# Gathers two at a time on GpSimd, tile 0's top layers among tile 1's products, and VectorE's adds for units 3 to 8, in a field-interaction tower on eight cores

## The chip, the cores and the metric

One Trainium2 chip, eight cores, one program on all of them; each core takes 256 of the 2048 rows, as two tiles of 128. The metric is the device time of the slowest core in microseconds. Cores 0 to 3 are die 0, cores 4 to 7 die 1.

## The reference

```python
e = jnp.stack([tbl_0[ids[:, 0]], ..., tbl_39[ids[:, 39]]], axis=1)   # 2048 x 40 x 32
vi, vj = e[:, I, :], e[:, J, :]                  # all 780 pairs i < j of 40 fields
z = jnp.einsum('bke,kef,bkf->bk', vi, W, vj)     # W: 780 x 32 x 32
h = jnp.concatenate([z, dense_ctx], axis=1)      # 2048 x 796
h = jnp.maximum(h @ W_top1 + b_top1, 0.0)        # 512
h = jnp.maximum(h @ W_top2 + b_top2, 0.0)        # 256
y = h @ W_top3                                   # 2048 x 1
```

The tables have 1000 to 125000 rows of 32 floats.

## The kernel before

Everything is written out by hand, engine by engine, with semaphores; no scheduler moves anything. Weights, tables and fields are split into a high part in the reduced matmul format and a low part, the rest, so that the products keep fp32's precision.

**Fields.** The 40 fields stand in five groups of eight. Groups 0 and 1 (the "hot" ones, the tables of 1000 and 1250 rows) are never gathered: their tables lie in SBUF as 125 keys by 8 or 10 parts. TensorE spreads the keys of a tile (`spread_keys`), VectorE compares (`compare`), TensorE picks rows by a one-hot matmul (`pick_rows` 0 to 11), VectorE masks the right part (`mask_rows`), TensorE sums (`sum_quad`), the sum is split in high and low (`split_hot` on ScalarE and VectorE), and `hot_values` and `hot_places` bring it into two layouts: `vt` (rows on partitions, for the products) and `et` (fields on partitions, four fields by 32, for the matmuls). The tables' low parts are formed by VectorE (group 0) and by GpSimd (group 1, `table_low_of`).

**Gathers.** Groups 2, 3 and 4 come by indirect DMA on GpSimd's queue: six batches q = 0 to 5 (group 2 + q // 2, tile q % 2) of eight gathers, 128 rows of 128 bytes each, in two halves `gathers(q, half)` (L385). The first gather of a batch waits until the batch before has landed; from the third on also until the buffer `raw` is free. Each gather adds 16 to `gathered[q]` when it has landed. ScalarE takes a landed batch by `met_fields(q)` (into `vt`) and `split_high(q)`, VectorE by `split_low(q)`, TensorE transposes it (`sources`), ScalarE copies it into `et`.

**Weights.** W is held four times by 32 partitions. Six chunks are loaded (`chunk(c)` on SyncE), ScalarE forms the high part, VectorE (chunks 0 and 1) or GpSimd (chunks 2 to 5, `weights_low`) the low part, and SyncE copies both four times within SBUF (`copies_of(c)`, 16 DMAs of 128 KB). Slots of class k wait for `w_in[k]`. VectorE's first product of unit 1 also waits for `w_in[1]`, since its buffer held chunk 1.

**The stream.** 50 slots n, in units: a unit is a class k and a tile t, of four slots (one for the small class 6); `UNITS` gives their order. In a slot TensorE forms `a_ps` from `et` and W (`a_of`, L555), and VectorE multiplies it with `vt` into `prod` (`multiply`, L920, 128 x 1024). When a unit is done, TensorE sums its 32 groups of columns by 32 transposing matmuls (`sums_of`), or by 16 where VectorE or GpSimd have added its halves before (`POOL_ADDS`, `VECTOR_ADDS`), ScalarE copies the sum, and TensorE multiplies it with W_top1 (`top1`). Tables by slot number place all the rest: `MET_AT`, `SPLIT_AT`, `SOURCES_AT`, `WEIGHTS_AT`, `TOP1_AT`, `RELU1_AT`, `TOP2_AT`, `TOP3_AT`. Every engine walks the same slots in order, so a ScalarE step that waits in slot 18 holds back all that ScalarE has behind it.

**The tail.** Behind the last slots come the last sums, the last `top1`, and for each tile `relu1`, `top2`, `relu2`, `top3`, `result` and a DMA of 128 outputs.

The gather waits of before:

```python
if q and not half:
    pool.wait_ge(gathered[q - 1], 16 * GROUP)
for i in range(4 * half, 4 * half + 4):
    pool.indirect_dma_start(out=raw[:, q % RAWS, i, :], ...).then_inc(gathered[q], 16)
```

Of the kernel before, what the change touches and what calls it, by code (L numbers as in the profile page):

```python
# [13 lines left out]
P = 128  # L14
# [69 lines left out]
def column_of(s):  # L84
# [18 lines left out]
A_PS_ORDER = ([("rows", x) for x in range(10)] + [("places", 0)] + [("rows", x) for x in (10, 11)]  # L103
              + [("places", x) for x in (1, 2, 3)])
MET_AT = {2: 1, 12: 2, 18: 3, 30: 4, 38: 5}
SPLIT_AT = {2: 0, 6: 1, 14: 2, 20: 3, 33: 4, 44: 5}
SOURCES_AT = {4: (0, 0), 5: (0, 1), 7: (1, 0), 8: (1, 1), 16: (2, 0), 17: (2, 1), 22: (3, 0), 23: (3, 1),
              42: (4, 0), 43: (4, 1), 45: (5, 0), 46: (5, 1)}
WEIGHTS_AT = {4: 4, 17: 5}
TOP1_AT = [28, 29, 30, 31, 32, 33, 35, 37, 41, 45, 49, 51, 51, 52]  # L110
RELU1_AT = [51, 52]
TOP2_AT = [52, 53]
TOP3_AT = [53, 54]
LAST = 55


def sums_at(n):

    out = []
    for u, (k, t) in enumerate(UNITS):  # L120
        if k == SMALL:
            count, pieces, first = 8, 1, 1 + (1 - t)
# [21 lines left out]
def build(nc, ids, ids_hot, ids_row, tables, hot_tables, w, w_s, dense, w1, b1, w2, b2, w3, ident, consts, out):  # L144
    with ExitStack() as ctx:
# [42 lines left out]
        x_s = flat_zt[0:EMB, 0:S_WIDTH]  # L188

# [122 lines left out]
        def _(sp):  # L312
# [21 lines left out]

            sp.wait_ge(table_low_done[0], 2)
            chunk(2)
            chunk(3)
# [735 lines left out]
```

## Time and profile before

| what | us |
|---|---|
| median of 3 runs | 161.84 (159.59 to 162.64) |
| profiled execution, its own time | 159.83 |
| span of its slowest core (core 0) | 158.0 |
| spans of all cores | 158.0, 156.4, 154.2, 155.8, 147.8, 145.5, 146.1, 146.7 |

The span runs from the first to the last instruction of a core; what lies around it is in the execution's own time. In the rows below PE is TensorE, DVE VectorE, ACT ScalarE, POOL GpSimd, SP SyncE; a `q` behind the name is the engine's DMA issue.

### The profile page before, as it was taken

Reading aid. Unit: us, or ns where it says so; the run is one execution under the profiler, and the core shown is the slowest. Engines: PE = TensorE matmul, PEld = TensorE weight load, DVE = VectorE, ACT = ScalarE, POOL = GpSimd, SP = SyncE. Lnnn points to the kernel's source line nnn. Section 1 sums busy time; section 2 is a strip of 40 time slices with the busy share of each in tenths; the row PEclk is TensorE's granted clock in tenths of the full one; section 3 lists DMA queues with packets and bytes.
Section 4 is the critical chain, followed back from the end, with each engine's and each line's share of the span. In section 5 each row is a group of like instructions: output and inputs, shape, how many; then the busy total and the mean of one; then the engine's idle time right before and its main releaser. Section 6 shows DMA issues by size and latency. Waiting matters only on the chain.

```text
span 158.0 us, 2268 instructions; the slowest of 8 cores (145.5 to 158.0 us)
## 1 busy us (share of the span) xinstructions
PE 119.7 (76%) x880; PEld 110.5 (70%) x880; DVE 96.3 (61%) x104; ACT 42.5 (27%) x80; POOL 93.6 (59%) x70
## 2 busy tenths in 40 slices
PE   0372799229894587959999968498989997997984
PEld 0251699219793575958898957497989896986972
DVE  0886978127320129656897789949699986773000
ACT  3055705012410563603202513020202023300352
POOL 2773997795885001797270879888849989600000
PEclk9999999975899879999999999869999999999999
DMA  2899229999966996589977300876570000000000
GB/s 35 209 300 318 95 78 312 216 235 237 225 142 166 284 232 137 146 230 219 204 176 193 149 10 15 183 211 155 129 287 3 0 0 4 0 0 0 4 0 0
DMA packets 9279, 21.89 MB, mean 138 GB/s; under 512 B 3490, under 2 KB 4436, under 8 KB 9140
## 3 DMA queue, kind: packets, MB, share of 16 engines
q1 hardware_dynamic: 7444, 20.88, 50.6%
q0 software_dynamic: 1536, 0.79, 3.2%
q8 instruction: 7, 0.11, 0.3%
q10 hardware_dynamic: 288, 0.07, 0.2%
q14 instruction: 4, 0.03, 0.1%
HBM read 8.91 MB, written 0.00 MB: 56 GB/s over the span
## 4 chain that ended last, share of the span: by engine, by line
PE 41%; DVE 19%; issue 10%; another core or an unknown queue 10%; POOL 7%; ACT 6%; DMA 5%; ACTq 0%; DVEq 0%
PE z_ps L594 14%; PE a_ps L571 11%; DVE prod L950 9%; DMA top_w<-w_d 3%; POOL raw L397 3%; POOL prod L413 3%; PE o_ps L614 3%; PE h_ps L614 3%; DVE et L872 3%; DVE w_sb L876 2%; PE t_ps L550 2%; DMA consts_sb<-consts_d 2%; PE a_ps L536 2%; DVE hl L911 2%
## 5 line engine op out<-in xcount | busy, mean ns | idle before, releaser
L950 DVE TENSOR_TENSOR prod<-a_ps,vt 128x1024 f32<-128x1024 f32 (+1 forms) x48 | 55.7, 1195 | 20.1 <-PE a_ps L571 17.6
L397 POOL DMA_INDIRECT raw<-tbl_d,ids_sb x48 | 48.6, 1012 | 32.3 <-DVE hl L911 12.5
L571 PE MATMUL a_ps<-w_sb,et 128*128 128x256 f32 (+3 forms) x208 | 35.5, 298 | 4.5 <-DVE prod L950 3.0
L594 PE MATMUL z_ps<-id_sb,prod 128*128 128x128 f32 (+2 forms) x272 | 35.0, 281 | 4.8 <-issue 3.9
L594 PEld LDWEIGHTS z_ps<-id_sb,prod 128*128 128x128 f32 (+2 forms) x272 | 31.2, 143 | 6.0 <-issue 5.4
L571 PEld LDWEIGHTS a_ps<-w_sb,et 128*128 128x128 f32 x208 | 27.5, 191 | 7.2 <-DVE prod L950 4.9
L413 POOL TENSOR_TENSOR prod<-prod 128x1024 f32<-128x1024 f32 x11 | 26.5, 2422 | 9.5 <-DVE prod L950 9.4
L902 DVE TENSOR_TENSOR prod<-a_ps,prod 128x640 f32<-128x640 f32 (+1 forms) x12 | 11.3, 955 | 12.2 <-remote 6.9
L495 PE MATMUL a_ps<-w_sb,et 128*128 128x256 f32 (+1 forms) x32 | 12.9, 409 | 7.4 <-issue 3.5
L754 ACT ACTIVATE zt<-z_ps 128x128 f32<-128x128 f32 (+2 forms) x14 | 3.9, 277 | 44.5 <-PE z_ps L594 37.5
L495 PEld LDWEIGHTS a_ps<-w_sb,et 128*128 128x128 f32 x32 | 8.7, 272 | 8.9 <-issue 5.4
L712 ACT ACTIVATE et<-t_ps 128x512 fp32r<-128x512 f32 x12 | 7.2, 599 | 24.7 <-PE t_ps L550 24.1
L497 PE MATMUL a_ps<-w_sb,et 128*128 128x256 f32 (+1 forms) x32 | 11.9, 379 | 0.0
L458 PE MATMUL z_ps<-w_sb 16*128 16x256 f32 x8 | 3.1, 491 | 10.8 <-DVE w_sb L841 5.5
L550 PE MATMUL t_ps<-id_sb,hl 128*128 128x128 f32 x48 | 7.4, 277 | 3.8 <-DVE hl L911 3.2
L458 PEld LDWEIGHTS z_ps<-w_sb 16*128 16x128 f32 x8 | 2.0, 307 | 11.6 <-DVE et L872 6.1
L497 PEld LDWEIGHTS a_ps<-w_sb,et 128*128 128x128 f32 x32 | 8.8, 275 | 0.0
L550 PEld LDWEIGHTS t_ps<-id_sb,hl 128*128 128x128 f32 x48 | 5.4, 141 | 4.6 <-DVE hl L911 3.6
L954 DVE TENSOR_TENSOR prod<-prod 128x1024 f32<-128x1024 f32 (+1 forms) x5 | 8.4, 1688 | 0.0
L511 PE MATMUL h_ps<-id_sb,prod 128*128 128x128 f32 x72 | 8.4, 273 | 0.0
L404 POOL TENSOR_TENSOR w_sb<-top_w,w_sb 128x1280 fp32r<-128x1280 f32 x2 | 6.8, 3412 | 2.3 <-ACT w_sb L695 2.3
L511 PEld LDWEIGHTS h_ps<-id_sb,prod 128*128 128x128 f32 x72 | 8.0, 141 | 0.0
(69 smaller groups left out, 130.3 us busy)
## 6 DMA issues: line engine op xcount, KB each, us to landing
w_sb<-w_sb SPq DMA_DIRECT2D x40, 128.0 KB, 6.2
w_sb<-top_w SPq DMA_DIRECT2D x40, 128.0 KB, 6.1
top_w<-w_d SPq DMA_DIRECT2D x4, 512.0 KB, 6.6
w_sb<-prod SPq DMA_DIRECT2D x16, 128.0 KB
top_w<-hot_tables_d SPq DMA_DIRECT2D x2, 640.0 KB, 12.3
top_w<-hot_tables_d SPq DMA_DIRECT2D x2, 512.0 KB
prod<-w_d SPq DMA_DIRECT2D x2, 512.0 KB, 12.8
top_w<-w_top_d SPq DMA_DIRECT2D x1, 1024.0 KB, 6.0
```

Source lines behind the costliest of these rows:

```text
L397: pool.indirect_dma_start(out=raw[:, q % RAWS, i, :], out_offset=None, in_=tables[f], in_offset=bass.IndirectOffsetOnAxis(ap=ids_sb[:, t, ...
L413: nc.gpsimd.tensor_tensor(*operands(u, h), ALU.add).then_inc(pool_added, 1)
L495: mm(to, keys, high.bitcast(F32R), start=True, stop=False, skip_group_check=True)
L497: last = mm(to, keys, low.bitcast(F32R), start=False, stop=True, skip_group_check=True)
L511: last = mm(h_ps[:, at:at + P], of[:, t, s, :], id_sb[:], is_transpose=True, start=s == 0, stop=s == PARTS[g] - 1, skip_group_check=True)
L550: last = nc.tensor.transpose(t_ps[:, u, :], of, id_sb[:])
L571: last = mm(a_ps[:, n % 2, column:column + width], of.bitcast(F32R), w_sb[:, at:at + width].bitcast(F32R), start=True, stop=True, skip_gro ...
L594: last = mm(z_ps[0:size, 0:P], of[:, e, 0:size], id_sb[:], is_transpose=True, start=e == 0, stop=e == count - 1, skip_group_check=True)
L614: last = mm(layer1(t)[:, o, :], w1_sb[0:size, k, P * o:P * o + P], zt[0:size, z_at(k), t, :], start=k == 0 and o == 0, stop=k == CLASSES - ...
L902: tt(to, of, mask, ALU.mult).then_inc(masked, 1)
L950: tt(to.rearrange("p e (j i) -> p j e i", j=4), of, met, ALU.mult).then_inc(a_free, 1)
L954: tt(*operands(u, h), ALU.add).then_inc(vector_added, 1)
```

## The change

GpSimd's gathers: the first of a batch waits for the batch before, as now; but the third, fifth and seventh now wait until all gathers of the batch that were issued before have landed. So no more than two are under way. GpSimd's order changes as well: the second half of batch 1 stands behind chunk 2's low part, the adds stand all behind the last gather, and there are five of them in place of eleven.

```diff
-                if q and not half:
-
-                    pool.wait_ge(gathered[q - 1], 16 * GROUP)
                 for i in range(4 * half, 4 * half + 4):
+
+                    if i % 2 == 0 and i:
+                        pool.wait_ge(gathered[q], 16 * i)
+                    elif i == 0 and q:
+                        pool.wait_ge(gathered[q - 1], 16 * GROUP)
...
             gathers(1, 0)
-            gathers(1, 1)
             pool.wait_ge(w_s_high, 1)
...
             weights_low(2)
+            gathers(1, 1)
+            weights_low(3)
             gathers(2, 0)
-            weights_low(3)
...
             gathers(4, 0)
-            add(*POOL_ADDS[0])
             gathers(4, 1)
             weights_low(5)
-            add(*POOL_ADDS[1])
             gathers(5, 0)
-            add(*POOL_ADDS[2])
             gathers(5, 1)
-            for x in POOL_ADDS[3:]:
+            for x in POOL_ADDS:
                 add(*x)
```

GpSimd before, from the two table parts (L404) on; `gathered0` and so on are the landings of a batch:

```order
L404 TENSOR_TENSOR w_sb<-top_w,w_sb 128x1280 [waits table_high_done] x2
L397 DMA raw<-tbl_d,ids_sb 128x32 [waits gathered0]
L397 DMA raw<-tbl_d,ids_sb 128x32 x7
L425 TENSOR_TENSOR w_sb<-zt,w_sb 32x896 [waits table_low_done1,w_s_high]
L409 TENSOR_TENSOR top_w<-top_w,w_sb 128x1024 [waits w_high,w_s_low]
L397 DMA raw<-tbl_d,ids_sb 128x32 [waits gathered1]
L397 DMA raw<-tbl_d,ids_sb 128x32 x3
L409 TENSOR_TENSOR top_w<-top_w,w_sb 128x1024 [waits w_high]
L397 DMA raw<-tbl_d,ids_sb 128x32 x4
L397 DMA raw<-tbl_d,ids_sb 128x32 [waits gathered2,v_ready2,l_split]
```

GpSimd now, the same place (L426 is the gather, L433 the table part, L438 a weight part):

```order
L433 TENSOR_TENSOR w_sb<-top_w,w_sb 128x1280 [waits table_high_done] x2
L426 DMA raw<-tbl_d,ids_sb 128x32 [waits gathered0]
L426 DMA raw<-tbl_d,ids_sb 128x32
L426 DMA raw<-tbl_d,ids_sb 128x32 [waits gathered1]
L426 DMA raw<-tbl_d,ids_sb 128x32
L453 TENSOR_TENSOR w_sb<-zt,w_sb 32x896 [waits table_low_done1,w_s_high]
L438 TENSOR_TENSOR top_w<-top_w,w_sb 128x1024 [waits w_high,w_s_low]
L426 DMA raw<-tbl_d,ids_sb 128x32 [waits gathered1]
L426 DMA raw<-tbl_d,ids_sb 128x32
```

Every second gather has a wait, and chunk 2's low part now stands between the halves of batch 1.

Units, adds and places: VectorE adds both halves of units 3 to 8 and one of unit 12; GpSimd has units 9 and 11 and half of 12. The small unit of tile 0 moves from slot 48 to slot 40, with its products in buffers of their own.

```diff
-UNITS = [(0, 0), (0, 1), (1, 0), (1, 1), (2, 0), (2, 1), (3, 0), (3, 1), (4, 0), (5, 0), (4, 1), (5, 1),
-         (SMALL, 0), (SMALL, 1)]
+UNITS = [(0, 0), (0, 1), (1, 0), (1, 1), (2, 0), (2, 1), (3, 0), (3, 1), (4, 0), (5, 0), (SMALL, 0),
+         (4, 1), (5, 1), (SMALL, 1)]
-POOL_ADDS = [(4, 0), (5, 0), (6, 0), (7, 0), (8, 0), (8, 1), (9, 0), (9, 1), (10, 0), (10, 1), (11, 0)]
-VECTOR_ADDS = [(4, 1), (5, 1), (6, 1), (7, 1), (11, 1)]
+POOL_ADDS = [(9, 0), (9, 1), (11, 0), (11, 1), (12, 0)]
+VECTOR_ADDS = [(u, h) for u in range(3, 9) for h in range(2)] + [(12, 1)]
-MET_AT = {2: 1, 12: 2, 18: 3, 30: 4, 38: 5}
-SPLIT_AT = {2: 0, 6: 1, 14: 2, 20: 3, 33: 4, 44: 5}
+MET_AT = {2: 1, 12: 2, 18: 3, 30: 4, 39: 5}
+SPLIT_AT = {2: 0, 6: 1, 14: 2, 20: 3, 34: 4, 41: 5}
-TOP1_AT = [28, 29, 30, 31, 32, 33, 35, 37, 41, 45, 49, 51, 51, 52]
+TOP1_AT = [15, 17, 18, 20, 24, 28, 40, 41, 42, 44, 45, 49, 52, 52]
```

The order of SyncE: the loads of chunks 4 and 5, which wait for both of GpSimd's table parts, go ahead of the copies of chunks 0 and 1; the biases and the dense input go first of all; W_top1 comes in three pieces in place of two, and the outputs go in one DMA.

```diff
-            sp.wait_ge(table_low_done[0], 2)
-            chunk(2)
-            chunk(3)
-            sp.wait_ge(w_low, 1)
-            copies_of(0)
-            sp.wait_ge(w_low, 2)
-            copies_of(1)
...
+            sp.wait_ge(table_low_done[0], 2)
+            chunk(2)
+            chunk(3)
+            sp.wait_ge(table_low_done[1], 2)
+            chunk(4)
+            chunk(5)
+            sp.wait_ge(w_low, 1)
+            copies_of(0)
+            sp.wait_ge(w_low, 2)
+            copies_of(1)
```

SyncE before, from chunk 1's load on (L333 loads the small class's weights); L322 loads a chunk, L318 copies one within SBUF:

```order
L322 DMA prod<-w_d 128x1024
L333 DMA zt<-w_s_d 32x896
L322 DMA top_w<-w_d 128x1024 x2
L318 DMA w_sb<-w_sb 32x1024 x2
L318 DMA w_sb<-prod 32x1024 x2
```

SyncE now, the same place (L349 loads a chunk, L345 copies):

```order
L349 DMA prod<-w_d 128x1024
L360 DMA zt<-w_s_d 32x896
L362 DMA zt<-dense_d 16x128 x2
L363 DMA b_sb<-b_top_d 128x4
L364 DMA b_sb<-b_top_d 128x2
L365 DMA w_sb<-w_top_d 128x2
L349 DMA top_w<-w_d 128x1024 x4
L345 DMA w_sb<-w_sb 32x1024 x2
L345 DMA w_sb<-prod 32x1024 x2
```

All four loads of chunks stand together ahead of the first copy, and the four small loads ahead of them.

The hot rows: comparing, picking, masking, summing and splitting are interleaved in a finer order (the split goes by quad, four of them, in place of two by group), VectorE's masks and chunk 0's low part come later, and `id`, `consts`, `ids` and `ids_hot` change places in their queues (the ids of the gathers now second).

The top: tile 0's `top1` calls come from slot 15 on, `top2(0)` in slot 47 and `top3(0)` in slot 48; each tile has its own `h1`, `h2` and its own 128 outputs, so tile 1 needn't wait for tile 0.

TensorE before, the end of the program (L571 products, L594 sums, L614 top1, L627 top2, L635 top3):

```order
L594 MATMUL z_ps<-id_sb,prod 128x128 x16
L594 MATMUL z_ps<-id_sb,prod 112x128 x16
L614 MATMUL o_ps<-zt,top_w 128x128 x4
L614 MATMUL h_ps<-zt,top_w 128x128 x4
L614 MATMUL o_ps<-zt,top_w 128x128 x4
L627 MATMUL t_ps<-raw,top_w 128x128 x8
L635 MATMUL h_ps<-raw,w_sb 1x128 x2
L627 MATMUL a_ps<-raw,top_w 128x128 x8
L635 MATMUL o_ps<-raw,w_sb 1x128 x2
```

TensorE now, the end (L596 products, L621 sums, L643 top1, L654 top2, L661 top3):

```order
L654 MATMUL t_ps<-zt,top_w 128x128 x8
L596 MATMUL a_ps<-w_sb,et 128x256 x4
L621 MATMUL z_ps<-id_sb,prod 128x128 x16
L661 MATMUL h_ps<-raw,w_sb 1x128 x2
L596 MATMUL a_ps<-w_sb,et 128x128 x4
L596 MATMUL a_ps<-w_sb,et 128x96 x4
L643 MATMUL o_ps<-zt,top_w 128x128 x4
L621 MATMUL z_ps<-id_sb,prod 128x128 x16
L621 MATMUL t_ps<-id_sb,prod 112x128 x8
L643 MATMUL o_ps<-zt,top_w 128x128 x8
L654 MATMUL t_ps<-zt,top_w 128x128 x8
L661 MATMUL o_ps<-raw,w_sb 1x128 x2
```

The top of tile 0 (`h_ps`, the first L654 and L661) now stands ahead of the last products, and one group of small sums is gone from the end.

## Rows read from the trace of the kernel before

**Rows 1.** Head of the page, core 0
```profile
span 158.0 us, 2268 instructions; the slowest of 8 cores (145.5 to 158.0 us)
```

**Rows 2.** Spans and clocks of the cores
```profile
die 0 (median of its cores): 156.1 us, clock 0.951
die 1 (median of its cores): 146.4 us, clock 0.977
```

**Rows 3.** Waits of core 0: engine, line, releaser: us in total, times, longest us
```profile
ACT w_sb L732 <- remote: 15.4, 2, 8.0
```

**Rows 4.** Timeline of VectorE, core 0: start us, us, engine, line, operation, count [idle before]
```profile
58.35 1.22 DVE L950 TENSOR_TENSOR prod<-a_ps,vt 128x1024 f32<-128x1024 f32 x1 [5.09 <-PE a_ps L571]
...
92.46 1.22 DVE L954 TENSOR_TENSOR prod<-prod 128x1024 f32<-128x1024 f32 x1
...
94.20 3.69 DVE L950 TENSOR_TENSOR prod<-a_ps,vt 128x1024 f32<-128x1024 f32 x3
...
119.11 6.98 DVE L950 TENSOR_TENSOR prod<-a_ps,vt 128x1024 f32<-128x1024 f32 x6
...
140.20 1.18 DVE L939 TENSOR_TENSOR prod<-a_ps,vt 128x512 f32<-128x512 f32 x2 [1.13 <-PE a_ps L571]
```

**Rows 5.** Timeline of VectorE, core 4
```profile
core 4 of [0, 1, 2, 3, 4, 5, 6, 7], span 147.8 us
...
46.13 3.35 DVE L950 TENSOR_TENSOR prod<-a_ps,vt 128x1024 f32<-128x1024 f32 x3 [3.99 <-issue]
```

**Rows 6.** Timeline of GpSimd, core 0
```profile
3.15 1.09 POOL L397 DMA_INDIRECT raw<-tbl_d,ids_sb  x1 [2.70 <-DMA ids_sb<-ids_d]
...
15.69 6.78 POOL L404 TENSOR_TENSOR w_sb<-top_w,w_sb 128x1280 fp32r<-128x1280 f32 x2 [2.30 <-ACT w_sb L695]
...
62.82 0.94 POOL L397 DMA_INDIRECT raw<-tbl_d,ids_sb  x1 [12.48 <-DVE hl L911]
64.06 0.95 POOL L397 DMA_INDIRECT raw<-tbl_d,ids_sb  x1 [0.30 <-issue]
...
77.97 0.95 POOL L397 DMA_INDIRECT raw<-tbl_d,ids_sb  x1 [3.20 <-DMA raw<-tbl_d,ids_sb]
...
92.53 1.97 POOL L397 DMA_INDIRECT raw<-tbl_d,ids_sb  x1 [0.30 <-issue]
```

**Rows 7.** Gathers, core 7, windows 2:17, 20:34, 36:56: count, median us to landing
```profile
raw<-tbl_d,ids_sb POOLq DMA_INDIRECT x8, 6.8
...
raw<-tbl_d,ids_sb POOLq DMA_INDIRECT x8, 6.7
...
raw<-tbl_d,ids_sb POOLq DMA_INDIRECT x9, 5.7
```

**Rows 8.** The same view, core 5, windows 56:70 and 70:86
```profile
raw<-tbl_d,ids_sb POOLq DMA_INDIRECT x8, 3.1
...
raw<-tbl_d,ids_sb POOLq DMA_INDIRECT x8, 3.3
```

**Rows 9.** Timeline of SyncE's queue, core 0
```profile
98.17 10.02 SPq L318 DMA_DIRECT2D w_sb<-top_w  x16
```

**Rows 10.** Timeline of ScalarE, core 0, a batch taken
```profile
88.94 0.66 ACT L721 ACTIVATE vt<-raw 128x256 f32<-128x256 f32 x1
...
91.02 0.62 ACT L703 ACTIVATE hl<-raw 128x512 fp32r<-128x512 f32 x1
```

**Rows 11.** Timeline of TensorE, core 0, the tail
```profile
148.32 1.06 PE L614 MATMUL h_ps<-zt,top_w 128*128 128x128 f32 x8
...
153.08 2.05 PE L627 MATMUL a_ps<-raw,top_w 128*128 128x128 f32 x16
```

**Rows 12.** Chain that ended last, core 0: start us, us, what
```profile
135.30 0.89 PE h_ps L614 x8
...
137.11 0.47 PE a_ps L571 x4
137.58 1.75 PE z_ps L594 x16
```

More of the change, by code:

```diff
@@ L121, in sums_at @@
         if k == SMALL:
-            count, pieces, first = 8, 1, 1 + (1 - t)
+            count, pieces, first = 8, 1, 3 - t
         elif u in HALVED:
@@ L375, in _ @@
             sp.dma_start(w2_sb, w2).then_inc(top_in, 16)
-            for t in range(TILES):
-                sp.wait_ge(y_ready, t + 1)
-                sp.dma_start(out[:, P * t:P * t + P], y_sb).then_inc(y_out, 16)
-            sp.wait_ge(y_out, 16 * TILES)
+            sp.wait_ge(y_ready, TILES)
+            sp.dma_start(out, y_sb).then_inc(y_out, 16)
+            sp.wait_ge(y_out, 16)
         @block.gpsimd
@@ L631, in top3 @@
             def top3(t):
-                to = layer1(t)[0:1, 0, :]
                 for k in range(O2):
                     pe.wait_ge(h2_ready, O2 * t + k + 1)
-                    last = mm(to, w3_sb[:, k:k + 1], h2_sb[:, k, :], start=k == 0, stop=k == O2 - 1)
+                    last = mm(layer1(t)[0:1, 0, :], w3_sb[:, k:k + 1], h2_sb[:, t, k, :], start=k == 0, stop=k == O2 - 1)
                 last.then_inc(top3_done, 1)
             pe.wait_ge(ident_in, 16)
-            for i in range(GROUP):
+            for i in range(4):
                 spread_keys(i)
-            for x in range(4):
-                pick_rows(x)
+            pick_rows(0)
+            pick_rows(1)
+            spread_keys(4)
+            pick_rows(2)
+            spread_keys(5)
+            pick_rows(3)
+            spread_keys(6)
+            spread_keys(7)
             sum_quad(0)
@@ L670, in _ @@
                         top1(u)
[L671 to L677 removed]
+                if n == TOP2_AT:
+                    top2(0)
+                if n == TOP3_AT:
+                    top3(0)
+            top2(1)
+            top3(1)
         @block.scalar
@@ L707, in copy_sources @@
                 act.wait_ge(e_transposed, 2 * q + half + 1)
-                if q == 4 and not half:
-                    act.wait_ge(a_ready, slot_number(10, 1) + 1)
+                if g == 4 and not half:
+                    act.wait_ge(a_ready, slot_number((8, 11)[t], 1) + 1)
                 at = source_at(GROUP * g + 4 * half)
@@ L802, in _ @@
                     met_fields(MET_AT[n])
+                for u, places, count in sums_at(n):
+                    if places[-1] == count - 1:
+                        copy_sums(u)
                 if n in SOURCES_AT:
@@ L933, in multiply @@
                 if kind == OWN_S:
-                    small = buffer_of(u)[:, 0:S_WIDTH].rearrange("p (e k) -> p e k", e=EMB)
-                    for half in range(2):
-                        width, place = 4 - half, V_AT[4] + 4 * half + 1
-                        to = small[:, :, 16 * half:16 * half + 4 * width]
-                        of = a[:, 512 * half:512 * half + 4 * EMB * width].rearrange("p (j e i) -> p j e i", j=4, e=EMB)
-                        last = tt(to.rearrange("p e (j i) -> p j e i", j=4), of, windows(t, place, 4, width), ALU.mult)
+                    for buffer, first, many in ([(buffer_of(u), 0, EMB)] if u != SMALL_UNIT
+                                                else [(small_halves[0], 0, EMB // 2), (small_halves[1], EMB // 2, EMB // 2)]):
+                        small = buffer.rearrange("p (e k) -> p e k", e=many)
+                        for half in range(2):
+                            width, place = 4 - half, V_AT[4] + 4 * half + 1
+                            to = small[:, :, 16 * half:16 * half + 4 * width]
+                            of = a[:, 512 * half:512 * half + 4 * EMB * width].rearrange("p (j e i) -> p j e i", j=4, e=EMB)
+                            met = windows(t, place, 4, width)[:, :, first:first + many]
+                            last = tt(to.rearrange("p e (j i) -> p j e i", j=4), of[:, :, first:first + many], met, ALU.mult)
                     last.then_inc(a_free, 1)
```

227 lines of the change are left out of this document (122 added, 105 removed).

## The prediction

> **What bounds the kernel now.** I read the page's head, the spans of the cores, the ranking of waits, then the timelines of GpSimd, SyncE and VectorE on core 0, and the landing times by window. Core 0 is the slowest, 158.0 us [rows 1]. The cores of die 0 need 156.1 us in the median, those of die 1 146.4 [rows 2]. Where do 10 us go? ScalarE on core 0 waits 15.4 us in two stretches for a releaser that the trace doesn't name ("remote") [rows 3]; the first product of core 0 starts at 58.35, core 4's at 46.13 [rows 4, 5]. From there on both take the same: 158.0 - 58.35 = 99.6 us and 147.8 - 46.13 = 101.7. So the kernel is a set-up of 46 to 58 us, which on die 0 holds some 12 us of pauses, and a stream of 50 slots with its tail.
>
> In the stream the reader is to see the beat and the tail. From slot 21 (94.20, the first of three) to slot 36 (the third of the six from 119.11, so 119.11 + 2 x 1.16 = 121.4) 15 slots take 27.2 us; from slot 48 (140.20) to the end it is 17.8 us [rows 4]. GpSimd lets gathers run: within a batch they follow each other by 1.25 us (62.82, 64.06), and for landed rows it waits between batches alone, 3.20 us ahead of the one at 77.97 [rows 6].
>
> **The change part by part.** *The waits of GpSimd.* Before, eight gathers of a batch are in flight together; now two. A pair then costs the step between two issues (1.25 us [rows 6]), the landing of the second, and the start of the next (0.3 us, the idle time ahead of every gather in these rows). Landings are in the trace (of cores 5 and 7, where every landing of a window has a record; core 0's view gives no median): medians of 6.8, 6.7 and 5.7 us in three windows up to 56 us, when the tables and the first copies of weights load the queues [rows 7]; 3.1 and 3.3 between 56 and 86 us, under copies alone [rows 8]. I take 8.3 us for a pair early, and 1.25 + 3.1 + 0.3 = 4.65 later, in place of 2.5; the bounds are 2.5 itself (a wait can only hold an issue back, so this part has no gain) and 8.3. What stands behind the waiting gather on GpSimd is the low parts of tables and weights, and for those wait TensorE, SyncE, and through them the stream. Step by step, in us:
> - Start at 3.6 in place of 3.15 [rows 6]: the ids' load now stands second on SyncE, one issue later. Batch 0: two pairs at 8.3 make 20.2; the third, with the tables landed, between 3.6 and 8.3, taken as 4.65: 24.9; the last pair issues in 2.2: 27.1.
> - The two table parts, 6.78 [rows 6]: 33.9. Before, this was 22.47 (15.69 + 6.78). So chunks 4 and 5, which now stand ahead of the first copies on SyncE, go out at 34, and the copies of chunks 0 and 1 from 35.2 to 55.4, 32 at 0.63 (16 in 10.02 us [rows 9]). Landed 3 to 4 later, about 59. Slot 4 waits for that: it starts at 59 on both dies, when core 0 had its first product at 58.35 and core 4 at 46.13. So the pauses of die 0 fall into time that is now waited away, and the finer order of the hot rows gains nothing for the same reason.
> - Batch 1: a pair 42.2; a second, whose landing covers the small part and a weight part, 50.5; a pair at 1.25 + 5.7 + 0.3 = 7.25: 57.7; the last, with a weight part beside its landing (taken at 3.6, between 5.7 and 3.1): 62.9.
> - Batch 2: four pairs, 18.6: 81.5. Batch 3: pairs to 86.2, 90.9 (chunk 4's low part beside the landing) and 95.5; the last is landed at 95.5 + 1.25 + 3.1 = 99.9. Before, batch 3 had landed by 77.97 [rows 6].
>
> *What that costs.* ScalarE takes batch 3 at slots 18 and 20 with two steps of 0.66 [rows 10] and a copy of sums between, and VectorE's split (0.7) waits for them: with the gaps 2.3, so slot 21 stands at 102.2 against 94.20: +8.0. Slot 14 waits the same way for batch 2, but that is inside this.
>
> *VectorE's adds.* From slot 21 to 36 it now does eight adds (units 5 to 8), GpSimd none; 15 products at 1.15, 8 adds at 1.22 [rows 4] and a split of 0.7 are 27.7, with 1 for waits 28.7 against 27.2: +1.5. GpSimd's adds were hidden before, so their going gains nothing here. Where an add of VectorE (92.46) ran beside a gather's issue (92.53), that took 1.97 in place of 0.95 [rows 4, 6]; at most 12 adds meet one, which is 0 to 12 us on the chain; most adds of units 3 and 4 fall into the wait for a landing, so I count 0.
>
> *Tile 0's top among tile 1's products, and the small unit at slot 40.* Before, behind slot 48 stand the add, sixteen sums, two groups of small sums, the last layers of tile 0 and those of tile 1. Now of the stretch 148.32 to 153.08 (4.8 us [rows 11]) only tile 1's 0.9 stays; one group of small sums is gone (about 1.5: eight sums and the copy that the next group waits for); tile 1's first ReLU, some 0.4, comes into the open: 17.8 - 3.9 - 1.5 + 0.4 = 12.8. The work isn't gone: TensorE has it between slots 36 and 48, some 20 us there (12 slots at 0.47, 56 sums at 1.75 for 16, six times top1 at 0.89 [rows 12], four groups of transposes and the last layers, 3), which with 1.5 of waits is 21.8, against 140.20 - 121.4 = 18.8 before: +3.0. Net -2.0.
>
> *Weights and the top's weights.* GpSimd's last weight part comes behind batch 4: 99.9 + 0.3 + three pairs of 4.65 + 2.2 + the part's 2.4 is 118.8. The copies of chunk 5 run 10 us and land 3 later: 132. Slot 36, at 102.2 + 28.7 = 130.9, wants them: +1.1. The last batch lands near 137, when slot 39 wants it, and the top's weights behind chunk 5 are wanted at slot 40: both at the edge, counted at 0, up to 3 each.
>
> The sum: 158.0 + 8.0 + 1.5 - 2.0 + 1.1 = 166.6 for the span, and the profiled execution has 1.8 us around its span (159.83 against 158.0): 168.4. The runs shown have a median of 161.84, 2 above the profiled one, but what they have above it may lie in the set-up that is waited away now, so I add nothing. Two gathers in flight in place of eight leave the queues a little lighter: 0.15 off each of the nine or ten pairs ahead of slot 21 takes 1.4 off. Forecast 167.0.
>
> **A rule against these landings.** The Trainium skill, "DMA: Bandwidth & Descriptors", section on the anatomy of one DMA (SWDGE path), gives about 2.0 us fixed per DMA plus bytes over 436 GB/s, so 2.04 for a gather's 16 KB, most of it the receipt. By that a pair would be an estimated 3.6 us, and batch 3 would land near 71. No window here shows such a median; the shortest median read is 3.1 [rows 8], so the sum goes by the rows.
>
> **The rivals.**
> 1. *Landings shrink once only two are in flight* (the fixed part alone). For it: 3.1 where 5.7 was, as soon as copies were fewer; against: the first gather of all, with none ahead of it, lies in the window with 6.8. With 2.4 (an estimate from the very start, when nothing else ran: the gather at 3.15 had waited 2.70 for the ids, whose load is SyncE's first [rows 6]) from 60 us on, a pair is 3.95; eight pairs up to the end of batch 3 bring slot 21 to 96.6, and 168.4 - 5.6 is 163, or 162 without the wait for chunk 5. Same.
> 2. *The waits don't decide*: early landings are short too, the tables come at 24, slot 4 at about 50, no pause of die 0 shows, and the saved tail counts. Then 147.8 (core 4) + 1.8 + 1.5 - 2.0 and some 4 for the pairs that remain: about 153. Faster. For it: die 1 has this set-up today; against: 6.8 and 6.7 in windows of the same load. It decides if the table parts are done before 28.
> 3. *Gathers as slow as at the start all through* (8.3 a pair), since SyncE's copies are now pushed into the same stretch: 3.65 more for each of the eight pairs of batches 2 and 3 makes +29; but copies wait for GpSimd too, and while they wait the queues are empty, so half of it is the price: 183. It decides from landings of 4.5 us on behind 60 us.
> 4. *The pauses of die 0 stay and add up* behind slot 4: 12 us more of set-up, of which the gate of batch 3 swallows most: 170. This lies in the forecast's range.
>
> **How the numbers follow.** The forecast and rival 4 get 0.52 (162 to 174), rival 1 0.25 (157 to 164), rival 2 0.15 (148 to 158), rival 3 0.08 (174 to 192). What a measurement can tell from no change is about 2%: 158.6 to 165.1. Slower: 0.45 of the first, rival 3: 0.53. Same: 0.07 of the first and 0.20 of rival 1: 0.27. Faster: rival 2 and 0.05 of rival 1: 0.20. The range leaves out half of rival 2 and half of rival 3: 154 to 178.
>
> **What would show it.** Right: GpSimd idle for landings in some 20 places, several us each early; table parts done near 34; slot 4 near 59 on both dies, the dies within 3 us; slot 21 near 102, behind a long wait of ScalarE for batch 3; a tail behind slot 48 of 12 to 13 us. Wrong: landings under 2.6 us; table parts before 28; VectorE waiting for TensorE, not for the split, ahead of slot 21; or die 0 still 10 us behind die 1.

## The result, and the profile after

The changed kernel takes 179.71 us (median of 10 runs, 178.00 to 183.89) where the kernel before takes 160.37 (158.68 to 162.64): a ratio of 1.1228, 95% interval 1.1159 to 1.1298. The forecast was 167.0, with a range up to 178: the sign was right, and the time lies outside the range. The profiled execution took 181.71 with a span of 179.9 us on core 1. (Some executions of a kernel are slower as a whole, the profiled one among them; ratios come from executions of a like state alone, and a kernel that had none gets no ratio, so its quieter die is compared.)

The dies, against [rows 2]:

```profile
die 0 (median of its cores): 177.6 us, clock 0.890
die 1 (median of its cores): 173.1 us, clock 0.881
```

Of the ten microseconds that die 0 was behind, 4.5 are left in this execution and none in the median of all of them (174.0 and 173.9), and both dies are far later than either was. The page of the changed kernel, core 1: first the chain that ended last by engine, then two groups (line, engine, operation, count | busy, mean ns of one | idle time ahead of them and what ended most of it):

```profile
DMA 44%; POOL 27%; PE 14%; issue 12%; ACT 1%; SPq 0%; POOLq 0%
...
L426 POOL DMA_INDIRECT raw<-tbl_d,ids_sb x48 | 51.5, 1073 | 76.2 <-DMA raw<-tbl_d,ids_sb 64.8
...
L754 ACT ACTIVATE vt<-raw 128x256 f32<-128x256 f32 x6 | 3.9, 644 | 40.7 <-DMA raw<-tbl_d,ids_sb 40.7
```

The reader is to see that the end is set by GpSimd: it issues gathers for 51.5 us and stands idle ahead of them for 76.2, of which landings ended 64.8; ScalarE waits 40.7 us for the same landings. Before, the tail of [rows 12] and the beat of VectorE [rows 4] set the end. VectorE's timeline on core 1, against [rows 4] (slot 4 is the second of the three from 56.47, slot 21 the first of the two from 107.20, slot 36 the second of the two from 135.43):

```profile
56.47 3.38 DVE L991 TENSOR_TENSOR prod<-a_ps,vt 128x896 f32<-128x896 f32 x3
...
107.20 2.35 DVE L991 TENSOR_TENSOR prod<-a_ps,vt 128x1024 f32<-128x1024 f32 x2
...
135.43 2.35 DVE L991 TENSOR_TENSOR prod<-a_ps,vt 128x1024 f32<-128x1024 f32 x2
...
148.34 1.22 DVE L991 TENSOR_TENSOR prod<-a_ps,vt 128x1024 f32<-128x1024 f32 x1 [4.48 <-ACT vt L757]
...
163.04 1.23 DVE L991 TENSOR_TENSOR prod<-a_ps,vt 128x1024 f32<-128x1024 f32 x1 [0.63 <-PE a_ps L596]
```

So slot 4 stands at 57.6 (the prediction had 59), slot 21 at 107.2 (102.2), slot 36 at 136.6 (132), slot 48 at 163.0 (153.8), the end at 179.9 (166.6). The set-up came near to what was worked out; the misses lie behind it. The chain that ended last, core 1, batches 2 and 3 and then batch 5 (a DMA piece reaches from the issue of a pair's second gather to its landing):

```profile
61.23 3.08 DMA raw<-tbl_d,ids_sb
...
65.77 2.76 DMA raw<-tbl_d,ids_sb
...
70.00 5.68 DMA raw<-tbl_d,ids_sb
...
77.58 4.32 DMA raw<-tbl_d,ids_sb
...
83.90 2.34 DMA raw<-tbl_d,ids_sb
...
91.77 1.77 POOL raw L426
...
93.81 4.49 DMA raw<-tbl_d,ids_sb
...
99.77 3.59 DMA raw<-tbl_d,ids_sb
...
136.60 6.82 DMA raw<-tbl_d,ids_sb
```

The seven landings of batches 2 and 3 that stand in the chain have a mean of 3.75 us and a median of 3.59; the sum of the prediction had 2.95 for each (3.1 [rows 8] less the 0.15 for lighter queues).

### The profile page after: what moved, and what is told of

Its sections match the earlier page's. It is cut to its first block, busy times and chain, and to the rows that moved or that the text cites. A ratio compares the mean times of both kernels' runs of the same rounds, so it can differ in the third digit from the quotient of the medians.

```text
span 179.9 us, 2253 instructions; the slowest of 8 cores (170.0 to 179.9 us)
## 1 busy us (share of the span) xinstructions
PE 127.3 (71%) x864; PEld 116.6 (65%) x864; DVE 105.8 (59%) x116; ACT 43.2 (24%) x82; POOL 80.8 (45%) x64
## 4 chain that ended last, share of the span: by engine, by line
DMA 44%; POOL 27%; PE 14%; issue 12%; ACT 1%; SPq 0%; POOLq 0%
DMA raw<-tbl_d,ids_sb 42%; POOL raw L426 18%; PE z_ps L621 5%; POOL top_w L438 3%; POOL w_sb L433 3%; POOL prod L442 3%; PE t_ps L654 2%; PE a_ps L596 2%; DMA ids_sb<-ids_d 2%; PE o_ps L643 2%; PE h_ps L643 1%; PE t_ps L621 1%; PE t_ps L575 1%; PE o_ps L661 0%; PE h_ps L661 0%
## 5 line engine op out<-in xcount | busy, mean ns | idle before, releaser
L426 POOL DMA_INDIRECT raw<-tbl_d,ids_sb x48 | 51.5, 1073 | 76.2 <-DMA raw<-tbl_d,ids_sb 64.8
L596 PE MATMUL a_ps<-w_sb,et 128*128 128x256 f32 (+3 forms) x208 | 37.6, 313 | 8.2 <-DVE prod L991 4.4
L596 PEld LDWEIGHTS a_ps<-w_sb,et 128*128 128x128 f32 x208 | 29.6, 205 | 11.5 <-DVE prod L991 6.3
L621 PE MATMUL z_ps<-id_sb,prod 128*128 128x128 f32 (+1 forms) x240 | 33.8, 299 | 3.7 <-DVE prod L995 3.3
L621 PEld LDWEIGHTS z_ps<-id_sb,prod 128*128 128x128 f32 (+1 forms) x240 | 30.6, 154 | 4.7 <-DVE prod L995 3.9
L995 DVE TENSOR_TENSOR prod<-prod 128x1024 f32<-128x1024 f32 (+1 forms) x13 | 18.9, 1452 | 0.0
L643 PE MATMUL o_ps<-zt,top_w 128*128 128x128 f32 (+1 forms) x56 | 9.7, 334 | 11.4 <-ACT zt L791 11.4
L643 PEld LDWEIGHTS o_ps<-zt,top_w 128*128 128x128 f32 (+1 forms) x56 | 8.9, 245 | 11.6 <-ACT zt L791 11.6
L442 POOL TENSOR_TENSOR prod<-prod 128x1024 f32<-128x1024 f32 x5 | 11.8, 2365 | 6.1 <-DVE prod L991 6.1
L754 ACT ACTIVATE vt<-raw 128x256 f32<-128x256 f32 x6 | 3.9, 644 | 40.7 <-DMA raw<-tbl_d,ids_sb 40.7
L945 DVE TENSOR_TENSOR hl<-raw,hl 128x512 fp32r<-128x512 f32 x6 | 5.0, 839 | 6.6 <-ACT hl L736 6.6
L643 PE MATMUL h_ps<-zt,top_w 128*128 128x128 f32 (+1 forms) x56 | 7.5, 276 | 1.0 <-DMA top_w<-w_top_d 1.0
```

The source lines that it names most:

```text
L426: pool.indirect_dma_start(out=raw[:, q % RAWS, i, :], out_offset=None, in_=tables[f], in_offset=bass.IndirectOffsetOnAxis(ap=ids_sb[:, t, ...
L442: nc.gpsimd.tensor_tensor(*operands(u, h), ALU.add).then_inc(pool_added, 1)
L596: last = mm(a_ps[:, n % 2, column:column + width], of.bitcast(F32R), w_sb[:, at:at + width].bitcast(F32R), start=True, stop=True, skip_gro ...
L621: last = mm(z_bank(u)[0:size], sum_operand(u, e, size), id_sb[:], is_transpose=True, start=e == 0, stop=e == count - 1, skip_group_check=True)
L643: last = mm(layer1(t)[:, o, :], w1_sb[0:size, k, P * o:P * o + P], zt[0:size, z_at(k), t, :], start=k == 0 and o == 0, stop=k == CLASSES - ...
L995: tt(*operands(u, h), ALU.add).then_inc(vector_added, 1)
```

## The experiments

All runs in one table: the median time, the ratio to the kernel before with its 95% interval where there is one, and, from the spans that every execution lists, the median core of the quieter and of the other die (median over a kernel's executions). The runs come from four chips, and the kernel before was run again beside each of them.

| kernel | us | ratio | quieter die | other die |
|---|---|---|---|---|
| before (medians beside the experiments) | 159.5 to 160.5 | 1 | 147.7 | 156.2 |
| changed | 179.71 | 1.123 (1.116 to 1.130) | 173.1 | 174.7 |
| e1 no pair waits | 167.76 | | 144.2 | 163.0 |
| e2 pair waits alone | 192.33 | | 184.6 | 186.2 |
| e3 late pairs | 160.55 | | 154.6 | 156.2 |
| e4 early pairs | 177.81 | | 159.2 | 169.4 |
| e5 four in flight | 165.24 | | 144.7 | 156.1 |
| e6 one wait a batch | 158.55 | | 147.5 | 150.7 |
| e7 last batch free | 179.51 | 1.132 (1.121 to 1.143) | 173.2 | 174.3 |
| e8 bursts cut by parts | 152.84 | | 142.5 | 149.5 |
| e9 half copies | 174.90 | | 167.4 | 170.6 |
| e10 spaced gathers | 178.71 | 1.121 (1.101 to 1.141) | 173.7 | 174.9 |
| e11 adds as before | 155.50 | 0.977 (0.949 to 1.005) | 148.3 | 153.0 |
| e12 before, bursts cut | 158.23 | 0.993 (0.986 to 1.000) | 151.1 | 153.1 |
| e13 sixteenth copies | 172.53 | 1.099 (1.093 to 1.106) | 165.1 | 165.8 |
| e14 = e8 again | 152.41 | 0.973 (0.969 to 0.978) | 142.5 | 149.0 |

**e1_no_pair_waits.** The changed kernel, GpSimd's waits as before:

```diff
-                    if i % 2 == 0 and i:
-                        pool.wait_ge(gathered[q], 16 * i)
-                    elif i == 0 and q:
+                    if i == 0 and q:
```

> The changed kernel with GpSimd's waits as before (once a batch, for the batch before); all the rest of the change stays. Theory A (the round trips of the gather pairs on GpSimd's queue make the whole loss): batch 3 has landed by 75 to 82 us instead of 103.4, and the time is 154 to 160 us. Rival B (the rest of the change, VectorE's adds beside the gathers' issues and SyncE's new order, makes half of the loss): 166 us or more.

On cores 4 to 7 theory A holds: 144.2 us, so that there the waits cost 29 us and the rest of the change gains some 3. The time, 167.76, lies in rival B's range, but cores 0 to 3 alone make it, with 163.0, and e2 rules B out. Core 2's timelines show why (VectorE, then TensorE, then GpSimd):

```profile
78.72 1.23 DVE L989 TENSOR_TENSOR prod<-a_ps,vt 128x1024 f32<-128x1024 f32 x1
85.70 1.22 DVE L989 TENSOR_TENSOR prod<-a_ps,vt 128x1024 f32<-128x1024 f32 x1 [5.75 <-remote]
...
80.21 0.70 PE L594 MATMUL a_ps<-w_sb,et 128*128 128x256 f32 x4
...
73.67 0.94 POOL L424 DMA_INDIRECT raw<-tbl_d,ids_sb  x1 [3.62 <-DMA raw<-tbl_d,ids_sb]
...
83.03 0.94 POOL L424 DMA_INDIRECT raw<-tbl_d,ids_sb  x1 [0.30 <-issue]
```

The matmuls that VectorE's product waits for end by the profile at 80.9, the product starts at 85.70, and the releaser has no name. In that time GpSimd issues eight gathers in a row, from 73.67 to 84.0. Each core has three such series behind 40 us. On cores 0 to 3 eleven of the twelve have a stop of this kind at their end (the twelfth, core 3's last, is stretched to 12.6 us), on cores 4 to 7 none, though the first two there are as dense.

**e2_pair_waits_alone.** The pair waits, put into the kernel before; nothing else.

> The kernel before with the waits ahead of every second gather and nothing else of the change. Theory A: 174 to 184 us, batch 3 landed at about 100 us. Rival B: 165 to 170 us, as the other half of the loss comes from the other parts.

192.33 us: rival B falls, and theory A was too low by 8. The waits alone are dearer than the whole change: on the quieter die 184.6 against 147.7. The rest of the change softens them.

**e3_late_pairs, e4_early_pairs.** The waits in four or in two of the six batches:

```diff
-                    if i % 2 == 0 and i:
+                    if i % 2 == 0 and i and q >= 2:     # e3; e4: q < 2
```

> The changed kernel with the pair waits in batches 2 to 5 alone, so 12 of 18 of them. Theory A with its detail that batch 2 starts at 60 us with the early waits and at 62.8 without (for it waits on the buffers of batch 0): the early waits cost nothing, 175 to 181 us. As the prediction had it, the early waits bring the table parts to 33.9 and set slot 4: then the set-up is shorter here and the time 168 to 174 us.

> The changed kernel with the pair waits in batches 0 and 1 alone, 6 of 18. Theory A with that detail: within 2 us of the kernel without any pair waits, 154 to 161 us. If the early waits set slot 4 as the prediction had it: 2 to 6 us above the kernel without pair waits.

Both expectations missed. e4 takes 177.81, ten more than e1, where 0 to 6 were expected; e3 takes 160.55, not 175 to 181 or 168 to 174. The detail in it was a misreading: the gather that started at 62.82 before [rows 6] opens batch 3, not batch 2. The early waits move the start of batch 2 from 42.7 us (median of the cores in e3) to 61.9, and that is their price: without them 154.6 instead of 173.1 on the quieter die. Taken one by one on that die, over e1's 144.2, the early waits cost 15.0, the late ones 10.4, both 28.9. And in e3 neither die is behind, though slot 4 stands at 51 on both:

```profile
die 0 (median of its cores): 153.8 us, clock 0.917
die 1 (median of its cores): 155.4 us, clock 0.945
```

**e5_four_in_flight, e6_one_wait_a_batch.** Fewer waits: in e5 a pair waits for the pair before the last (odd pairs count on a semaphore of their own), in e6 only the fifth gather of a batch waits.

```diff
+                    if i == 4:
+                        pool.wait_ge(gathered[q], 32)          # e6: 64, and no wait at 6
+                    elif i == 6:
+                        pool.wait_ge(gathered_odd[q], 32)
```

> The changed kernel, but GpSimd waits ahead of a pair for the pair before the last one, so up to four gathers are in flight instead of two. Theory A (each pair pays a whole round trip): a pair then takes half a round trip, about 4 us early and 2.5 later, and cores 4 to 7 come to 146 to 152 us (173.1 with two in flight, 143.1 without the waits). Theory P (cores 0 to 3 are held up wherever eight gathers follow each other without a gap, and a wait inside the batch ends that): cores 0 to 3 within 4 us of cores 4 to 7, and the time 150 to 158 us. Rival (the hold-up of cores 0 to 3 comes from dense work, whatever the gathers do): cores 0 to 3 at 158 us or more, the time above 160.

> The changed kernel with one wait inside a batch, ahead of its fifth gather for the first four, instead of three. Theory A: a third of the 30 us that the pair waits cost cores 4 to 7 stays, 153 us there. Theory P: the longest series is four gathers, so cores 0 to 3 aren't held up: 153 to 158 us in all. Rival of dense work: cores 0 to 3 some 10 us above cores 4 to 7, 163 to 170 us in all.

e5 is theory A to the number on the quieter die (144.7: four in flight cost nothing), but the other die is at 156.1 there, so theory P's range missed: the waits hardly ever bite behind 70 us, where GpSimd still issues six or eight in a row. At most four are under way at once there, so the hold-up does not need eight in flight. e6 never issues more than four and has the dies 3 us apart; its time of 158.55 lies just above the range given, its quieter die (147.5) below the 153.

**e7_last_batch_free.** No pair waits in batch 5 (`and q < 5`).

> The changed kernel with the pair waits in batches 0 to 4 and none in batch 5. If batch 5 and GpSimd's adds that stand behind it set the tail: cores 4 to 7 some 6 to 9 us shorter than 173.1, and the time 171 to 175 us. If slot 36 and the weights of chunk 5 set it, as the prediction had it: no more than 3 us, 177 us or more.

179.51: no gain, so the first of the two expectations fell and the second stood. Counted in VectorE's products, slots 36 to 41 take 9.7 us in the changed kernel (median of the cores, 12.5 on the worst) and 7.5 here; but the time is that of the slowest core, and on core 1 here the other gate is late, so that what batch 5's waits cost in the time is not shown. Its chain (each row start, us, what):

```profile
123.51 2.39 POOL top_w L438
125.92 0.51 SPq L345
...
135.40 4.46 DMA w_sb<-top_w
...
140.00 1.19 PE a_ps L596 x4
```

GpSimd's last weight part, the copies of chunk 5, their landing, slot 36: the gate that the prediction named, at 140.0 instead of 132. Behind it TensorE works almost without a gap to the end at 176.8.

**e8_bursts_cut_by_parts.** e1, with the weight parts that GpSimd has to do anyway put between the halves of batches 2 and 4, and one wait in batch 5:

```diff
             gathers(1, 1)
-            weights_low(3)
             gathers(2, 0)
+            weights_low(3)
             gathers(2, 1)
...
             gathers(4, 0)
-            gathers(4, 1)
             weights_low(5)
+            gathers(4, 1)
             gathers(5, 0)
+            pool.wait_ge(gathered[5], 64)
             gathers(5, 1)
```

> The changed kernel without the pair waits, with GpSimd's weight parts put between the halves of batches 2 and 4 and one wait between the halves of batch 5, so that from batch 1 on no more than four gathers follow each other. Theory P: cores 0 to 3 come down from 161.3 us to that of cores 4 to 7 (143.1), within 4 us: 146 to 152 us in all, faster than both kernels. Rival of dense work: cores 0 to 3 stay near 160 us, 163 to 168 in all.

152.84, faster than both kernels. The quieter die is where it was (142.5), the other falls from 163.0 to 149.5: most of the stop went, though not all, as theory P had asked for no more than 4 us between the dies and 152 in all.

**e9_half_copies, e13_sixteenth_copies.** The changed kernel with lighter copies: what is left out is never copied, and the products of classes 2 to 5 read other weights in its place. e13 has 16 in place of 2.

```diff
+                        size = SLOT // 2 if c >= 2 else SLOT
-                        sp.dma_start(w_sb[EMB * r:EMB * r + EMB, at:at + SLOT],
-                                     of[EMB * i:EMB * i + EMB]).then_inc(w_in[c], 16)
+                        sp.dma_start(w_sb[EMB * r:EMB * r + EMB, at:at + size],
+                                     of[EMB * i:EMB * i + EMB, 0:size]).then_inc(w_in[c], 16)
...
-                at = SLOT * s
+                at = SLOT * (s - 8 * (k // 2) if k in (2, 3, 4, 5) else s)
```

> The changed kernel with its pair waits, in which the copies of chunks 2 to 5 move only the first half of each row, so half the bytes (the second half isn't copied, and classes 2 to 5 read the weights of classes 0 and 1). Theory C (the copies in the DMA queues make the landings longer than the 3.1 us of the prediction): the eight pairs of batches 2 and 3 go from 5.2 us to 4.5 or less, batch 3 has landed by 98 us instead of 104, and the time is 171 to 176 us. Rival (a round trip is what it is, whatever SyncE copies): batch 3 at 102 us or later, 177 to 181 us.

> The changed kernel with its pair waits, in which the copies of chunks 2 to 5 move a sixteenth of each row (the rest isn't copied, and classes 2 to 5 read the weights of classes 0 and 1). If the copies' bytes are all of it: the eight pairs of batches 2 and 3, 41.9 us in the changed kernel and 37.5 with half the bytes, come to 33 to 35 us, and the time to 170 to 173 us. If half the bytes took all that the copies had in it and the rest is the round trip and the weight part: 36.5 to 38 us for the eight, and 174 to 176 us.

From the first gather of batch 2 to the first of batch 4 (core 1 of the changed kernel: 104.15 - 60.00 = 44.2; medians of the eight cores here) it is 42.0 us with the whole copies, 37.5 with half, 35.6 with a sixteenth; the time goes 179.7, 174.9, 172.5. Theory C held in e9's time; a pair took 4.7, not 4.5 or less, and batch 3 had landed at 100 (median of the cores), not by 98. So of the 42.0 some 6 are the copies' bytes, 4.5 of them gone with the first half; what is left, close to 4.5 a pair, is the round trip with the weight part. e13's 35.6 lies between its two ranges, its time in the upper half of what the bytes alone would give. How it looks in the DMA view, core 5, 62 to 104 us (issues: count, KB each, median us to landing), first the changed kernel and, behind the line of dots, its window 104 to 122, where hardly a copy runs:

```profile
w_sb<-w_sb SPq DMA_DIRECT2D x20, 128.0 KB, 3.1
...
raw<-tbl_d,ids_sb POOLq DMA_INDIRECT x16, 3.5
...
raw<-tbl_d,ids_sb POOLq DMA_INDIRECT x8, 2.7
```

and e9, 62 to 104 us:

```profile
w_sb<-w_sb SPq DMA_DIRECT2D x23, 64.0 KB, 2.1
...
raw<-tbl_d,ids_sb POOLq DMA_INDIRECT x18, 2.6
```

A gather lands in 3.5 us beside copies of 128 KB, in 2.6 beside copies of 64 KB, in 2.7 beside next to none.

**e10_spaced_gathers.** No pair waits; behind each gather two small subtractions:

```diff
+                    for n in range(2):
+                        if q or i or n:
+                            pool.wait_ge(idle_done, 2 * (GROUP * q + i) + n)
+                        sub(idle_sb[:], id_sb[:], id_sb[:], ALU.subtract).then_inc(idle_done, 1)
+                    pool.wait_ge(idle_done, 2 * (GROUP * q + i) + 2)
```

> The changed kernel without the pair waits, but with two small subtractions on GpSimd behind each gather (128 x 128, into a tile that nobody reads), so that gathers follow each other by about 2 us instead of 1.25 and no landing is waited for. If the hold-up of cores 0 to 3 comes from how close the gathers are issued: cores 0 to 3 within 5 us of cores 4 to 7, and the time 147 to 154 us. If it comes from how many are in flight or from dense work: cores 0 to 3 at 157 us or more, the time above 159.

The dies are nearly equal (173.7 and 174.9), but the time is 178.71, 25 us above the expectation, which had forgotten that GpSimd's queue is the chain. Its timeline on core 5, batch 2 and the first of batch 3:

```profile
56.86 0.96 POOL L426 DMA_INDIRECT raw<-tbl_d,ids_sb  x1 [1.76 <-DMA raw<-tbl_d,ids_sb]
...
58.99 0.96 POOL L426 DMA_INDIRECT raw<-tbl_d,ids_sb  x1 [0.27 <-POOL idle_sb L435]
...
78.39 0.96 POOL L426 DMA_INDIRECT raw<-tbl_d,ids_sb  x1 [4.73 <-DMA raw<-tbl_d,ids_sb]
```

A batch takes 78.39 - 56.86 = 21.5 us, as with the pair waits (44.2 for two on core 1). With no landing waited for within a batch, 0.9 us of filler behind each gather costs what the waits cost. It doesn't matter what fills the queue: what stands in it ahead of slot 21 comes out at the end (32 gathers with 0.88 more each are 28 us; the quieter die is 29.5 above e1's).

**e11_adds_as_before.** e8, with `POOL_ADDS` and `VECTOR_ADDS` as before the change (units renumbered), three adds between the halves of batches 4 and 5.

> The kernel of the run with bursts cut by weight parts (152.8 us), but the adds divided between GpSimd and VectorE as before the change (eleven on GpSimd, three of them between the halves of batches 4 and 5; five on VectorE). The prediction's term (VectorE's eight adds cost 1.5 us between slots 21 and 36): 151 us here. Against it stands that from slot 21 to 36 cores 4 to 7 took 29.6 us before and 26.3 without the pair waits: then 154 to 157 us here.

155.50 against e8's 152.84, and on the quieter die 148.3 against 142.5. So VectorE's adds do not cost 1.5 us; they gain, 5.8 on the quieter die and about 3 in the time. It is the whole division that is priced so: with GpSimd's adds, chunk 5's low part goes back behind batch 4 too, and the wait in batch 5 goes. The loss stands from slot 21 to 36 (31.2 us on the quieter die, 25.3 in e8).

**e12_before_bursts_cut.** The kernel before, `gathers(1, 1)` moved behind `weights_low(2)`, `weights_low(3)` ahead of batch 2, and `pool.wait_ge(gathered[2], 64)` between its halves.

> The kernel before, with the two halves of batch 1 on either side of the weight parts on GpSimd and one wait between the halves of batch 2; no pair waits and nothing else of the change. Theory P (series of eight gathers hold up cores 0 to 3): cores 0 to 3 come from 156.6 us to 148 to 152, and the time to 151 to 155 us. Rival: cores 0 to 3 at 155 or more, the time 158 to 161.

The dies come within 2 us of each other (151.1 and 153.1, before 147.7 and 156.2), as theory P says, but the time gains only 0.7% (158.23, inside the rival's range): the quieter die loses 3.4. Core 4, GpSimd:

```profile
47.71 0.95 POOL L397 DMA_INDIRECT raw<-tbl_d,ids_sb  x1 [0.30 <-issue]
59.09 0.94 POOL L397 DMA_INDIRECT raw<-tbl_d,ids_sb  x1 [10.43 <-DMA raw<-tbl_d,ids_sb]
```

Waiting under the first copies for the four gathers of a half took 10.43 us here. Over the eight cores the one wait takes 1.75 to 10.43, and the spans follow it almost in order, from 147.4 on the core with 1.75 to 157.3 on the one with 10.43. The cut by weight parts (e8) has no such price.

**e14_bursts_cut_again.** e8 once more, on another chip.

> The same kernel as in the run with bursts cut by weight parts (152.8 us): the rest of the change without pair waits, no more than four gathers in a row from batch 1 on. 151 to 154 us, 4 to 5.5% below the kernel before; if the first result was a good draw, 156 us or more.

152.41 us, 2.7% below the kernel before (0.969 to 0.978), less than the 4% expected; all its executions (151.2 to 153.1) lie below all of the kernel before beside it (156.5 to 162.8).

```profile
die 0 (median of its cores): 141.7 us, clock 0.982
die 1 (median of its cores): 149.2 us, clock 0.954
```

Here cores 4 to 7 are the later die, as they are in the kernel before on that chip (147.5 and 156.0): which die is held up belongs to the chip.

## Why the prediction was wrong

1. *The mechanism was right*: the landings, waited for pair by pair on GpSimd's queue, set the end (42% of the chain are gather landings, 18% their issues), and e1 shows it by taking the waits out (28.9 us less on the quieter die) and e2 by putting them in alone. The rest of the change, with the long series of gathers cut, is a gain (e8, e14).
2. *The set-up was right in its sum,* in part by luck, as its errors cancel. Predicted and measured on core 1: table parts done 33.9 and 32.24, slot 4 59 and 57.6 (median of the cores 59.0), batch 2 begun 62.9 and 60.00 (61.9). The start was off by 1.2 (3.6 and 4.79); the first two pairs took 8.9 and 6.7 in place of 8.3. The reason given for the dies was wrong: the pauses of die 0 were not "waited away". e3 has slot 4 at 51 on both dies and no pauses either, so it is not the waited-away time that hides them; they are gone in the kernels whose series of gathers are cut to pairs.
3. *The step that failed is the term for a pair behind 60 us, 4.65.* It carried the landings of the kernel before, 3.1 us [rows 8], over to the changed kernel, and took 0.15 a pair off for lighter queues. Here they are longer: 3.75 in the mean of the seven, which makes 7 x 0.8 = 5.6 us on core 1. That the term was a median is not the reason. The first window of [rows 8] (core 5, 56 to 70 us) and, behind the line of dots, core 5 of the changed kernel, 62 to 104 us:

```profile
DMA to landing us min/median/max: 2.4/3.1/3.6
...
DMA to landing us min/median/max: 2.3/3.5/4.9
```

No mean of that first window can be above 3.6, and it is 3.1 like the median; of core 1's seven the median too, 3.59, is far above 2.95. The long ones are the pairs that meet a load of the top's weights and the copies behind it (5.68 and 4.32 from 70.0 us on, 4.49 and 3.59 from 93.8 on, against 2.34 in the one quiet stretch of the same chain). e9 and e13 show that the copies' bytes weigh some 6 us on these eight pairs. Why landings were 3.1 and 3.3 beside the same kind of copies before, no run shows. In the median of the cores slot 21 stands at 107.5, 6.7 behind the forecast.
4. *VectorE's adds beside a gather's issue* were bounded by 0 to 12 us and counted as 0. In the chain three issues ahead of slot 21 are long (1.37, 1.52 and 1.77 in place of 0.94): 1.8 us there. Points 3 and 4 make 7.4 of the 7.6 by which batches 2 and 3 ran over on core 1 (43.4 us from 60.00 to ScalarE's taking of batch 3 at 103.39, where the sum had 35.8); the early start of batch 2 gave 2.9 back, and from there to slot 21 it took 3.8 us, not 2.3, as slot 20 and its add waited for batch 3 too.
5. *The price of the adds, +1.5, had the wrong sign.* From slot 21 to 36 it is 29.4 us, close to the 29.8 of the sum, but here VectorE also waits. The figure of before that it was held against, 27.2, was read on core 0, whose die was held up; the quieter die needed 29.6. e11 shows what the adds are worth: 5.8 there.
6. *The tail.* In e14 slots 36 to 48 take 20.7 and the rest 14.7 us on all cores, together 35.4 where the prediction had 21.8 and 12.8, and before had 36.6 (158.0 - 121.4 [rows 4]): the net gain is 1.2, not 2.0. On core 1 of the changed kernel it is 26.5 and 16.9. Batch 5, "at the edge, counted at 0, up to 3", holds slot 41 up by 4.48 us there: its pairs go by the term of point 3 too, and their landings took 3.94, 4.46 and 6.82 (e7 shows that without its waits chunk 5's weights can stand there instead). Behind that TensorE's granted clock is 0.51 from 150 to 152 us, near the lower of its two levels (1.2 and 2.4 GHz), after it had stood 2.38 us for a product; then it is 1.00 again, and from 164 us on 0.81. Core 2 has 1.00 to its end and needs 14.7 behind slot 48, as five more cores do; cores 0 and 1, at 0.81, need 16.8 and 16.9. The 14.7 is still 1.9 above the prediction's 12.8.
7. *The slowest core.* The sum was for one core. With 24 round trips on each, the cores of one execution spread over 170.0 to 179.9 us; the median core is some 4 us ahead of the slowest (median over the executions). Before, the cores of die 0 lay between 154.2 and 158.0.

For core 1 these add up: slot 21 6.4 late against the forecast (which had it at 102.2 - 1.4), -0.4 up to slot 36, 4.7 up to slot 48 and 4.1 behind it make 14.8, which is 179.9 less the 165.2 that the forecast gives for the span, but for rounding. So on this core, the slowest, more of the miss stands behind slot 36 than ahead of slot 21; in the median of the cores 6.7 of 10.0 stand ahead (107.5 and 175.2).

The Trainium skill, "DMA: Bandwidth & Descriptors", section on the anatomy of one DMA (SWDGE path), has 2.0 us fixed plus bytes over 436 GB/s, an estimated 2.04 us for a gather and 3.6 for a pair. With next to no copies around it the trace comes near: landings of 2.34 us in the chain and pairs of 3.8 (82.68 to 86.49). Beside copies the measurement decides, 3.5 in the median. The forecast went by rows of the kernel before, and the changed kernel's landings are not theirs.

## What to carry to other kernels

Where a change makes one engine wait for round trips in series, count them, price each under the load that its own stretch will have after the change, with a margin for landings that meet other transfers, and then take the slowest of the cores, since waits in series spread them. A step between two issues costs the same whether it is a wait or work, once that queue is the chain; four gathers in flight were free here (e5's quieter die), two were not. If a series of DMA issues must be broken up, break it with work that the engine owes anyway (e8) rather than with a wait (e12).

## What the hardware showed that was not expected

**A series of gathers stops the cores of one die.** The longer the series that GpSimd issues without a gap, the further one die falls behind: 19 us with three series of eight behind 40 us (e1), 11 with six to eight (e5), 8.5 in the kernel before (one series of eight from 22 us on, fours behind it), 7 with fours 2.5 us apart (e8), 3 with fours and a landing between (e6), 1 to 2 with pairs or with 0.9 us of filler behind each (the changed kernel, e3, e10). Length is not all of it, since e12, whose series are fours as e8's, has its dies 2 apart; and the sizes are rough: in one execution of e5 the cores of that die lie between 146.6 and 166.4 us. The one series of eight in e7's batch 5, which VectorE's adds stretch to 12.8 us on core 0 (121.9 to 134.7), leaves the dies 1 us apart. In the stop TensorE, VectorE and ScalarE stand, GpSimd and the transfers go on (core 2 of e1, 81.0 to 85.6 us: TensorE and VectorE not busy at all, the granted clock 1.00, the DMA engines busy by 0.82), and the signal of a matmul that the profile shows as done comes some 5 us late. Which die it is belongs to the chip (cores 0 to 3 on three chips of the experiments, cores 4 to 7 on the fourth). That shorter series mean less of it is shown (e1 against e8); what holds the cores up the trace doesn't say, and no run here settles it: matmul ends are modelled in the profile, so whether TensorE itself stood or only its signal was late is open.

**An add of VectorE and GpSimd shut each other out.** The Trainium skill, "SBUF — State Buffer", section "SBUF: two separate sides", says that the two share a pair of ports as an exclusive lock when VectorE reads two tensors from SBUF and GpSimd's operation reads SBUF as well: who is first holds it for its whole instruction. The trace of the changed kernel agrees, core 1, VectorE:

```profile
85.98 1.22 DVE L995 TENSOR_TENSOR prod<-prod 128x1024 f32<-128x1024 f32 x1
...
90.40 2.30 DVE L995 TENSOR_TENSOR prod<-prod 128x1024 f32<-128x1024 f32 x1
```

and GpSimd:

```profile
86.49 1.52 POOL L426 DMA_INDIRECT raw<-tbl_d,ids_sb  x1 [1.65 <-DMA raw<-tbl_d,ids_sb]
...
89.23 2.38 POOL L438 TENSOR_TENSOR top_w<-top_w,w_sb 128x1024 fp32r<-128x1024 f32 x1
91.77 1.77 POOL L426 DMA_INDIRECT raw<-tbl_d,ids_sb  x1 [0.16 <-issue]
```

The add of 90.40 takes 2.30 in place of 1.22: it ends 1.1 us behind the weight part (91.61), so it began its work when that ended. The gather issued at 91.77 ends at 93.54, 0.84 behind that add (92.70), and the one at 86.49 ends 0.81 behind the add of 85.98. Here, then, the issue of a gather is shut out as a weight part is.
